# Scratch rows per unit of four heads, stacks awaited per unit, and a memset replaced by a copy

## The edit

The scratch is laid out so that for one unit the four heads' 512 tokens of one part of one row of the heads are 4 KB in one piece; QS and KS1 get the same order. A unit's stack is three transfers of 24 partitions x 4 KB for queries and three for keys, and TensorE waits for one unit. Four units are loaded at the start, then two behind each of T1 to T6. GpSimd writes the ones of V1 and KSB at the start in pieces, as f32 words that hold two bf16 ones; the later memset of KSB is gone, and a transfer of 3 rows x 16 KB copies the ones over what the hidden layer left. RAW moves to the memory of the last chunk. One semaphore per name with running counts takes the place of one for each stage.

```diff
-STACK_BEHIND = ({0: ((1, 0),), 1: ((1, 1),), 2: ((1, 2), (2, 0)), 3: ((2, 1),), 4: ((2, 2), (3, 0)), 5: ((3, 1),), 6: ((3, 2),)},
-                {1: ((1, 0), (1, 1), (1, 2)), 5: ((2, 0), (2, 1)), 6: ((2, 2),), 7: ((3, 0),), 8: ((3, 1),), 9: ((3, 2),)})
+STACK_BEHIND = {1: (4, 5), 2: (6, 7), 3: (8, 9), 4: (10, 11), 5: (12, 13), 6: (14, 15)}
+ONES_PAIR = 1.0 + 0x3F80 / 2.0 ** 23
...
-        RAW = QSA[:, NH * S:2 * NH * S].bitcast(F32)[:, 0:NT * 2 * D].rearrange("p (n w d) -> p n w d", n=NT, w=2)
+        RAW = QSA[:, 3 * NH * CH:4 * NH * CH].bitcast(F32).rearrange("p (n w d) -> p n w d", n=NT, w=2)
...
-        scrQ1 = nc.dram_tensor("scr_q1", [P, 3, B * S], BF16, kind="Internal").ap()
-        scrK1 = nc.dram_tensor("scr_k1", [P, 3, B * S], BF16, kind="Internal").ap()
+        scrQ1 = nc.dram_tensor("scr_q1", [DH, 3, NCH, NH, CH], BF16, kind="Internal").ap()
+        scrK1 = nc.dram_tensor("scr_k1", [DH, 3, NCH, NH, CH], BF16, kind="Internal").ap()
...
-            def stack(dst, scr, by_part, s, parts=range(3)):
-
-                for a in parts:
-                    for c in range(3):
-                        r = DH * (3 * a + c)
-                        load(dst[r:r + DH], scr.rearrange("(h d) q s -> d q h s", h=NH)[:, a if by_part else c], s)
+            def spill(scr, c, parts, s):
+
+                load(scr[:, :, c].rearrange("d q h s -> h d q s"), parts, s)
+
+            def stack(dst, scr, c, g, by_part, s):
+
+                rows = scr[:, :, c, 4 * g:4 * g + 4, :].rearrange("d q h s -> d q (h s)")
+                for a in range(3):
+                    one = rows[:, a].unsqueeze(1).to_broadcast([DH, 3, 4 * CH])
+                    load(dst[3 * DH * a:3 * DH * (a + 1)], one if by_part else rows, s)
...
                 scratch(0)
-                for third in range(3):
-                    stack_third(0, third)
+                for u in range(4):
+                    stack_unit(u)
...
-                        for c, third in STACK_BEHIND[a].get(u, ()):
-                            stack_third(c, third)
+                        for ahead in STACK_BEHIND.get(u, ()):
+                            stack_unit(ahead)
...
             load(Wqkv, A["L1_attn_W_qkv"], "wqkv_in")
+            load(KSB[SHIFT_ROW:ROWS, 0:NH * TK], KSB[SHIFT_ROW:ROWS, NH * TK:2 * NH * TK], "ks_copy")
...
-            pool.memset(KSB[64:96, NH * TK:2 * NH * TK], 1.0).then_inc(sm("ks_ones"), 1)
-            pool.wait_ge(sm("ks_ones"), 1)
-            pool.memset(V1[:, :, :, :], 1.0).then_inc(sm("consts"), 1)
+            pool.wait_ge(sm("consts"), N_CONST)
+            for t in range(TK // P):
+                pool.memset(V1[:, t], 1.0).then_inc(sm("v_ones"), 1)
+            pool.wait_ge(sm("v_ones"), TK // P)
+            for piece in range(KS_PIECES):
+                at = (NH * TK + piece * 2 * CH) // 2
+                pool.memset(KS_ONES[:, at:at + CH], ONES_PAIR).then_inc(sm("ks_ones"), 1)
+            pool.wait_ge(sm("ks_ones"), KS_PIECES)
+            for n in range(TK // P, NT):
+                pool.memset(V1[:, n], 1.0).then_inc(sm("v_ones"), 1)
+            pool.wait_ge(sm("v_ones"), NT)
+            for piece in range(KS_PIECES, 3 * KS_PIECES):
+                at = (NH * TK + piece * 2 * CH) // 2
+                pool.memset(KS_ONES[:, at:at + CH], ONES_PAIR).then_inc(sm("ks_ones"), 1)
+            pool.wait_ge(sm("ks_ones"), 3 * KS_PIECES)
...
-            pool.wait_ge(sm("consts"), N_CONST)
-            pool.wait_ge(sm("xadd2"), NCH)
-            pool.memset(KSB[64:96, :], 1.0).then_inc(sm("ks_ones"), 1)
-            pool.wait_ge(sm("ks_ones"), 2)
...
-                        while stacked < 2 * b + c:
-                            stacked += 1
-                            pe.wait_ge(sm(f"qstack{a}_{stacked}"), 16 * 9)
-                            if a == 1:
-                                pe.wait_ge(sm(f"kstack1_{stacked}"), 16 * 9)
+                        if stacked < step[1]:
+                            stacked = step[1]
+                            pe.wait_ge(sm(f"stack_{stacked % 8}"), 96 * a + (48, 96)[a] * (stacked // 8 + 1))
```

More of the change, by code:

```diff
@@ L42, with before @@
 MASKED = -1e30
+STAGE_COUNTS = {"xn": (16,) * 6, "xtp": (16,) * 6, "xt": (4,) * 6, "y": (16, 0, 16, 16, 16, 16), "xadd": (4, 0, 4, 4, 4, 4),
+                "hidp": (8, 0, 8), "hid": (8, 0, 8), "spread": (8, 0, 8), "hm": (8, 0, 8), "gteq": (2, 0, 2), "rank": (1, 0, 1),
+                "t8p": (4, 0, 4, 4, 0, 4), "t8": (4, 0, 4, 4, 0, 4), "lg": (1, 0, 1, 1, 0, 1), "gsub": (1, 0, 1, 1, 0, 1),
+                "gexp": (1, 0, 1, 1, 0, 1), "sel": (2, 0, 2, 1, 0, 1), "ye": (0, 0, 0, 16, 0, 16), "comb": (0, 0, 0, 16, 0, 16)}
+def before(name, k):
+    return sum(STAGE_COUNTS[name][:k])
 def attention_units():
@@ L239, in macaron_kernel @@
         b2parts = PR[0:E, 3, 2 * P:2 * P + 3 * P // 2].bitcast(BF16).rearrange("p (q d) -> p q d", q=3)
-        scrA = nc.dram_tensor("scr_k0", [P, 3, TK], BF16, kind="Internal").ap()
-        scrQ0 = nc.dram_tensor("scr_q0", [P, 3, B * S], BF16, kind="Internal").ap()
-        scrQ1 = nc.dram_tensor("scr_q1", [P, 3, B * S], BF16, kind="Internal").ap()
-        scrK1 = nc.dram_tensor("scr_k1", [P, 3, B * S], BF16, kind="Internal").ap()
+        scrA = nc.dram_tensor("scr_k0", [DH, 3, 1, NH, TK], BF16, kind="Internal").ap()
+        scrQ0 = nc.dram_tensor("scr_q0", [DH, 3, NCH, NH, CH], BF16, kind="Internal").ap()
+        scrQ1 = nc.dram_tensor("scr_q1", [DH, 3, NCH, NH, CH], BF16, kind="Internal").ap()
+        scrK1 = nc.dram_tensor("scr_k1", [DH, 3, NCH, NH, CH], BF16, kind="Internal").ap()
         PS = [ctx.enter_context(nc.psum_tensor(f"PS{i}", [P, 2 * CH], F32)) for i in range(4)]
@@ L251, in bank @@
             return PS[i // 2][:, (i % 2) * CH:(i % 2 + 1) * CH]
+        KS_PIECES = NH * TK // (2 * CH)
         def score_bank(n):
@@ L282, in ring_base @@
             return 2 * a
-        N_CONST = 4 + 1 + 1 + E + 1
+        N_CONST = 4 + 1 + 1 + E
         @block.sync
@@ L327, in scratch, with stack_unit @@
                 def scratch(c):
-                    here = slice(c * CH, (c + 1) * CH)
                     if a == 0:
                         sp.wait_ge(sm("parts0"), c + 1)
-                        load(scrQ0[:, :, here], PARTS[0], f"scr0_{c}")
+                        spill(scrQ0, c, PARTS[0], f"scr0_{c}")
                         return
                     sp.wait_ge(sm("parts1"), 2 * c + 1)
-                    load(scrQ1[:, :, here], PARTS[0], f"scr1_{2 * c}")
+                    spill(scrQ1, c, PARTS[0], f"scr1_{2 * c}")
                     sp.wait_ge(sm("parts1"), 2 * c + 2)
[L337 to L342, removed]
+                    spill(scrK1, c, PARTS[1], f"scr1_{2 * c + 1}")
+                def stack_unit(u):
+                    b, half, g = units[u]
+                    c = 2 * b + half
                     if a == 0:
                         sp.wait_ge(sm(f"scr0_{c}"), 16)
-                        stack(QS[:, b, :, cols], scrQ0[:, :, here], True, f"qstack0_{c}", (third,))
+                        stack(QS[0:SHIFT_ROW, c, 4 * g:4 * g + 4, :], scrQ0, c, g, True, f"stack_{u % 8}")
                         return
                     sp.wait_ge(sm(f"scr1_{2 * c}"), 16)
-                    stack(QS[:, b, :, cols], scrQ1[:, :, here], True, f"qstack1_{c}", (third,))
+                    stack(QS[0:SHIFT_ROW, c, 4 * g:4 * g + 4, :], scrQ1, c, g, True, f"stack_{u % 8}")
                     sp.wait_ge(sm(f"scr1_{2 * c + 1}"), 16)
-                    sp.wait_ge(sm("ks_ones"), 2)
-                    stack(KS1[:, b, :, cols], scrK1[:, :, here], False, f"kstack1_{c}", (third,))
+                    stack(KS1[0:SHIFT_ROW, c, 4 * g:4 * g + 4, :], scrK1, c, g, False, f"stack_{u % 8}")
                 def shift_rows(u):
@@ L383, in _ @@
             sp.wait_ge(sm("k0_parts"), 1)
-            load(scrA, PARTS[0], "k0_scr")
+            spill(scrA, 0, PARTS[0], "k0_scr")
             sp.wait_ge(sm("k0_scr"), 16)
-            sp.wait_ge(sm("ks_ones"), 1)
-            stack(KS0, scrA, False, "k0_stack")
+            sp.wait_ge(sm("ks_ones"), KS_PIECES)
+            for g in range(NH // 4):
+                stack(KS0[0:SHIFT_ROW, 4 * g:4 * g + 4, :], scrA, 0, g, False, "k0_stack")
             attention_dma(0)
-            sp.wait_ge(sm("xadd2"), NCH)
+            sp.wait_ge(sm("xadd"), before("xadd", 2) + NCH)
             load(Wqkv, A["L1_attn_W_qkv"], "wqkv_in")
+            load(KSB[SHIFT_ROW:ROWS, 0:NH * TK], KSB[SHIFT_ROW:ROWS, NH * TK:2 * NH * TK], "ks_copy")
             attention_dma(1)
             for b in range(B):
-                sp.wait_ge(sm("xadd5"), NCH // B * (b + 1))
+                sp.wait_ge(sm("xadd"), before("xadd", 5) + NCH // B * (b + 1))
                 load(out[b].rearrange("(p j) d -> p j d", j=J), X[:, b * J:(b + 1) * J, :], "stored")
@@ L440, in link @@
                 pool.wait_ge(sm("pool_chain"), pool_chain[0])
-            pool.wait_ge(sm("xn1"), NT)
```

(75 more changed lines are left out.)

62 lines of the change are left out of this document (30 added, 32 removed).

## The program it belongs to

```python
x = L0_attn_queries                                   # 2 x 1024 x 128
x = x + 0.5 * _L0_ffn_ref(_layernorm(x), ...)         # each expert takes its top 512 tokens of 1024
x = x + _L0_attn_ref(_layernorm(x), keys, values, ...)# 16 heads of 8; 512 outside keys and values
x = x + 0.5 * _L0_ffn_ref(_layernorm(x), ...)
x = x + 0.5 * _L1_ffn_ref(_layernorm(x), ...)         # 8 dense experts, top 2 of each token
x = x + _L1_attn_ref(_layernorm(x), ...)              # causal, 16 heads of 8, q and k normalised
x = x + 0.5 * _L1_ffn_ref(_layernorm(x), ...)

# inside the first attention
score = jnp.einsum('bhsd,bhtd->bhst', qh, kh) / jnp.sqrt(jnp.float32(DH))
attn = jax.nn.softmax(score, axis=-1)
a = jnp.einsum('bhst,bhtd->bhsd', attn, vh)
a = jnp.transpose(a, (0, 1, 3, 2)).reshape(q.shape[0], q.shape[1], q.shape[2])
return a + queries
```

## Where the time went without the edit

| what | value |
|---|---|
| median of 3 runs | 1004.32 us (1000.47 to 1007.83) |
| the profiled execution's own time, and its span | 990.83 us, 988.5 us |
| PE, DVE, ACT, POOL busy | 75%, 71%, 38%, 14% |
| mean granted TensorE clock | 0.794 |
| chain that ended last | PE 44%, DVE 36%, DMA 9%, SPq 4% |
| transfers into QSA from scratch, into KSB from scratch | 72 and 45, of 128.0 KB |

### Its profile

The page is one execution under the profiler, slowest core; times in us unless marked ns, Lnnn a source line. Parts: engine busy times, 40 slices in busy tenths (PEclk is TensorE's granted clock), DMA queues, the critical chain, the costliest instruction groups (busy, mean ns, idle before and its releaser), DMA issues.

```text
span 988.5 us, 12084 instructions
## 1 busy us (share of the span) xinstructions
PE 739.7 (75%) x3899; PEld 317.1 (32%) x3899; DVE 699.0 (71%) x1808; ACT 376.5 (38%) x777; POOL 139.3 (14%) x305
## 2 busy tenths in 40 slices
PE   3897198989999837906946028488989989986696
PEld 2564022222222124704423013233333333322542
DVE  7645098779999655496996229588976599923598
ACT  1303026657777713001004001353656765675000
POOL 5002201001010100091000000231111341221000
PEclk9655559889999967556977555886988999999598
DMA  4400414341000000000000531601344300000001
GB/s 110 64 1 9 71 17 66 59 50 29 13 13 13 12 6 1 1 8 0 1 0 16 75 38 45 106 29 38 49 60 55 56 17 8 7 7 11 0 1 42
DMA packets 30789, 29.76 MB, mean 30 GB/s; under 512 B 4984, under 2 KB 28040, under 8 KB 30728
## 3 DMA queue, kind: packets, MB, share of 16 engines
q1 hardware_dynamic: 30728, 29.01, 17.1%
HBM read 18.25 MB, written 6.16 MB: 25 GB/s over the span
## 4 chain that ended last, share of the span: by engine, by line
PE 44%; DVE 36%; DMA 9%; SPq 4%; issue 4%; ACT 3%; POOL 0%; DVEq 0%; ACTq 0%; POOLq 0%
DVE MX L1151 12%; PE PS L747 10%; PE PS L729 9%; PE PS L700 8%; DVE X L1046 6%; SPq L290 4%; DMA KSB<-scr_k 4%; DVE RQ L873 3%; PE PS L500 3%; DMA QSA<-scr_q 3%; PE PS L576 2%; ACT PR L826 2%; DVE XD L1208 2%; DMA XD<-OG 2%; PE PS L579 1%
## 5 line engine op out<-in xcount | busy, mean ns | idle before, releaser
L1151 DVE TENSOR_REDUCE MX<-PS 128x1 f32<-128x512 f32 (+3 forms) x560 | 342.3, 667 | 129.2 <-PE PS L703 72.6
L826 ACT ACTIVATE PR<-PS 128x512 f32<-128x512 f32 (+3 forms) x640 | 302.5, 539 | 290.1 <-PE PS L729 289.0
L700 PE MATMUL PS<-KSB,QSA 72*128 72x512 bf16 (+3 forms) x640 | 234.2, 394 | 113.0 <-DMA KSB<-scr_k 61.3
L729 PE MATMUL PS<-QSA,KSB 75*128 75x512 bf16 (+3 forms) x640 | 220.4, 369 | 7.5 <-ACT PR L826 6.2
L747 PE MATMUL PS<-PR,V 128*16 128x512 f32 (+3 forms) x1280 | 159.3, 565 | 3.3 <-ACT PR L826 1.3
L477 POOL TENSOR_SCALAR_AFFINE_SELECT PR<-PR 128x128 f32<-128x128 f32 x256 | 75.0, 302 | 385.3 <-ACT PR L826 381.2
L700 PEld LDWEIGHTS PS<-KSB,QSA 72*128 72x128 bf16 x640 | 66.8, 105 | 189.1 <-issue 94.8
L729 PEld LDWEIGHTS PS<-QSA,KSB 75*128 75x128 bf16 x640 | 60.9, 101 | 188.7 <-ACT PR L826 126.1
L774 ACT ACTIVATE XD<-PS 128x512 f32<-128x512 f32 x24 | 17.7, 765 | 177.8 <-PE PS L494 177.8
L1046 DVE SCALAR_TENSOR_TENSOR X<-PS,SEL,X 128x128 f32<-128x128 f32 x256 | 71.3, 344 | 3.1 <-PE PS L591 1.4
L494 PE MATMUL PS<-ident,XN 128*128 128x128 f32 x96 | 23.5, 418 | 66.7 <-DVE XN L895 66.7
(11 more groups left out here) (178 smaller groups left out, 637.5 us busy)
## 6 DMA issues: line engine op xcount, KB each, us to landing
QSA<-scr_q SPq DMA_DIRECT2D x72, 128.0 KB
KSB<-scr_k SPq DMA_DIRECT2D x45, 128.0 KB
XD<-OG SPq DMA_DIRECT2D x128, 32.0 KB
scr_q<-XD SPq DMA_DIRECT2D x8, 384.0 KB, 2.9
scr_k<-XN SPq DMA_DIRECT2D x4, 384.0 KB, 3.4
X<-in_L_attn_queries SPq DMA_DIRECT2D x2, 512.0 KB, 3.8
out_x<-X SPq DMA_DIRECT2D x2, 512.0 KB, 2.6
We<-in_L_ffn_We SPq DMA_DIRECT2D x1, 512.0 KB
```

What stands on the lines that cost most here:

```text
L700: mm = pe.matmul(dst[:, o:o + w], QS[0:SHIFT_ROW, b, 4 * g + i, s0:s0 + P], KSof(b)[0:SHIFT_ROW, 4 * g + i, t0:t0 + w], start=True, stop=n ...
L729: pe.matmul(score_bank(n)[:, 0:CH - off], KSof(b)[0:ROWS, 4 * g + i, tt * P:(tt + 1) * P], QS[0:ROWS, b, 4 * g + i, c * CH + off:(c + 1) * ...
L826: act.activation(PR[:, n % NSLOT, off:CH], score_bank(n)[:, 0:CH - off], ACT.Exp)\
L1151: dve.tensor_reduce(MX[:, u % 2, t0 // CH, st, i0:i0 + nh], bank(m % 4)[:, 0:nh * w].rearrange("p (i t) -> p i t", i=nh), AX, ALU.max)\
```

## Measured

New time over old: 0.8882, so faster.

| | before | after |
|---|---|---|
| median, us | 1001.03 (988.69 to 1012.2, 10 runs) | 884.59 (883.18 to 891.23, 10 runs) |
| ratio, with 95% interval | | 0.8882 (0.8842 to 0.8923) |
| profiled execution, and its span | 990.83, 988.5 | 892.01, 890.2 |
| mean granted TensorE clock there | 0.794 | 0.801 |

The ratio and its interval compare the means of the fast executions alone; the ratio of the two medians above is 0.884.

What follows compares the result with a forecast made beforehand. The prediction took the stack transfers as the limit at the attention starts, where TensorE stands still. Savings of 16 + 3.5 + 27 + 12.8 + 25.8 + 4 = 89 us from 1004 gave 915; it forecast 916 us, range 892 to 942.

Steps and rivals of the forecast that it cites:

- the six savings: Gains summed over the kernel: 16 + 3.5 + 27 + 12.8 + 25.8 + 4 = 89 us.
- the transfer rate: Stack loading, second attention: even at the old rate, a quarter lands after about 10 of 39 us.
- 3.5 us for its second wait: First attention: TensorE's second wait for a stack (26.8 less 23.3) gained, 3.5 us.
- The start of attention one, 16 us: First attention's start: unit 0 lands about 4 us after the spill, not 20, gaining 16 us.
- The memset, 25.8 us: Behind the second routed feed-forward: a copy replaces GpSimd's 27.4 us memset, freeing a 25.94 us VectorE operation; 25.8 us gained.
- the pieces at the start, 4 us: Kernel start: short memsets let VectorE through between them; 4 us gained of a 4.55 us operation and its successor.
- The start of attention two, 27 us: Second attention's start: waiting for a quarter gains 27 us, as first exponentials need three units and queued shift rows.
- I expect little else to move: Rest of both attentions: stays bound by TensorE and VectorE, with some gain perhaps lost to shift rows behind transfers.
- The later stall of attention two, 12.8 us: Second attention, second chunk: the 12.8 us wait should vanish, since only two units are loaded at a time.
- 1004 less 89: Whole kernel: the summed gain of 89 us taken from 1004 us, giving 915 us.
- The strongest way to the slower side: Second attention: few DMA engines, 96 transfers need 384 us against some 350, kernel near 1025 us; chance of slower 0.03.

## Afterwards

### Why the prediction was wrong, and what the change did

Measured: 884.6 us, a ratio of 0.888 to the kernel before, where 916 us was forecast with a range from 892 to 942. The sign was right, and each of the six savings was there, but the sum of 89 us was too small against 98 us between the two traces and 116 between the medians. The step that failed is the transfer rate: the forecast let TensorE start after a quarter of a stack but left the transfers at their old pace, which for the second attention gave 27 us. The stack came in at 146 GB/s where it had been 59, and that start gained 35.0 us. The second step that failed is the belief that little else would move in the first attention, with 3.5 us for its second wait; that stretch gained 10.8. The rest of the miss is the basis of the sum, terms read from one trace and taken from a median; all three are below.

**Main cause.** Two separate things stood on the path. First, each attention began with TensorE idle, for 23.3 and 48.5 us, while a whole chunk's stack came in, in the second attention at 59 GB/s. After the change it waits 7.7 and 13.4 us. Transfers cut by unit of four heads do this in two ways: a quarter is enough to start, and the packets no longer fall on the same 8 partitions for as long before going to others. With the whole first chunk awaited but the new transfers kept, the kernel took 904.0 us, 19.4 more, with waits of 15.4 and 24.6 us. With the whole chunk awaited and rows of 1 KB in the order that fills 8 partitions at a time, it took 931.2 us, with waits of 24.4 and 47.6 us, as before the change; rows of 1 KB by themselves cost nothing. Second, one 0.17 us operation of VectorE stood for 25.9 us beside GpSimd's memset of 27.4 us. With the writing of the ones changed alone, the kernel before took 963.7 us, ratio 0.968; with the memset put back the changed kernel took 909.7 us, 25.1 more.

**The 4 KB rows do nothing for the time here.** With rows of 1 KB, and the transfers still cut by unit, the kernel took 883.8 us, though its first stack in attention two came in at 93 GB/s and not 146. The change's own layout of the scratch is not its cause of gain.

Point by point:

- *The start of attention one, 16 us, with the first unit landing 4 us after the spill.* Measured 15.7, by cutting both traces at the spill and at the first maxima. Both halves of the mechanism are in it: with the whole chunk awaited the wait was 15.4 us, between the old 23.3 and the new 7.7.
- *The memset, 25.8 us, and the pieces at the start, 4 us.* Measured 24.1 to 25.1 and 3.8. The operation that stood (423.04 plus 25.94) ended with the memset (421.55 plus 27.40), both at 449.0. The Trainium skill, page SBUF — State Buffer, section "Who interferes with whom", has it so: `tensor_scalar` can take the port pair that VectorE shares with GpSimd, and the second to ask is blocked for the whole instruction of the first. The traces agree: 25.9 us beside the long memset, 0.46 us beside the short pieces.
- *The start of attention two, 27 us.* Measured 35.0. This step failed. It counted a quarter of the stack at the old rate, about 10 us after the spill where the whole took 39, which can give 29 us at most, and settled on 27 because the first exponentials need three units and the shift rows (the row maxima on their way into the stack) queued behind four. But the stack came at 146 GB/s, all four units were issued 15 us after the spill, and the exponentials followed the first maxima by 25.8 us, as they had before by 26.6. The whole gain of the start was passed on.
- *"I expect little else to move" in attention one, 3.5 us for the second wait.* Measured 10.8. This step failed too. There were two stalls, not one: 3.5 us for a stack until 170.9 us, and one of 4.6 us until 212.0 us that the list of waits put down to VectorE. VectorE itself stood 5.7 us for the output heads' transfer, which was issued in the one queue behind stack transfers and landed 8.9 us later. From the timeline of the kernel before:

```profile
170.92 0.61 PE L700 MATMUL PS<-KSB,QSA 72*128 72x512 bf16 x1 [3.47 <-DMA QSA<-scr_q]
210.46 0.95 DVE L1206 RECIPROCAL XD<-XD 128x128 f32<-128x128 f32 x1 [5.70 <-DMA XD<-OG]
212.02 0.61 PE L700 MATMUL PS<-KSB,QSA 72*128 72x512 bf16 x1 [4.64 <-DVE MX L1151]
```

  And behind each stall TensorE ran at a lower granted clock. Windows of the kernel before, the last three numbers being granted clock, DMA share and GB/s:

```profile
164.00:171.00 7.00, 3.53 (x20) 1.01 (x19) 4.44 (x10) 3.75 (x7) 1.76 (x2) 1.00 0.57 69
171.00:180.00 9.00, 9.00 (x32) 2.07 (x32) 4.57 (x7) 3.58 (x6) 0.00 (x0) 0.50 0.33 44
205.00:212.00 7.00, 2.38 (x14) 0.52 (x12) 1.54 (x3) 2.24 (x5) 0.00 (x0) 0.99 0.57 74
212.00:220.00 8.00, 7.96 (x28) 1.82 (x30) 6.75 (x13) 3.88 (x8) 0.00 (x0) 0.58 0.17 22
```

  TensorE was idle for half of 164 to 171 us at a granted 1.00, and then ran all of 171 to 180 us at 0.50 (1.2 of 2.4 GHz); much the same again from 205. Neither stall is there after the change. The two stalls are 8.1 of the 10.8 us; that the clock is the other 2.7 fits, but no run isolates it.
- *The later stall of attention two, 12.8 us.* This term was 4 us too large. The stall is gone, but the stretch from first maxima to last score shrank by 8.8 us only. The changed kernel's trace has its own stretches at a low clock there:

```profile
660.00:680.00 20.00, 18.79 (x162) 7.68 (x163) 13.94 (x29) 14.55 (x38) 9.98 (x36) 1.00 0.03 8
680.00:700.00 20.00, 19.05 (x95) 6.22 (x92) 14.26 (x25) 8.91 (x22) 5.70 (x20) 0.57 0.06 15
```

  At granted 1.00 TensorE did 162 matmuls in 18.8 us, at 0.57 it did 95 in 19.1. That this ate the missing 4 us fits, but no run isolates it.
- *1004 less 89.* The terms came from one execution of 990.83 us and were taken from a median of 1004. Between the two traces the change is 98.3 us; between the medians, 116.4. The profiled execution of before lay 10.2 us below its median and that of after 7.4 above. This 18 us is more than all the mis-sized terms come to (9 us net: 8.0 and 7.3 too small, 4.0 and 1.7 too large). Which execution was profiled is chance. The scatter of before, 988.7 to 1012.2 us, shrank to 883.2 to 891.2, and it stayed wide (954.3 to 984.5) when only the writing of the ones was changed. So it goes with the old stacks, though the changed kernel with the memset put back still spread over 12 us. By what path it varies is not settled. The kernel with only the ones changed had a later stall of 21.6 us in an execution 10 us above its median, and then 30 us at a granted 0.50; but the kernel before had 12.8 us in its trace of 990.8 us and 17.6 in one of 983.3.
- *The strongest way to the slower side, rows spread over so few DMA engines that a 96 KB transfer takes 4 us, ending near 1025 us.* Its 1025 does not follow from its own terms: 34 us more in the second attention (384 less 350), and the 49 us gained outside it, would give about 989. It did not come: the share of busy DMA engines stayed at 0.56, and a 96 KB transfer left every 0.4 to 0.7 us.

### What to carry to other kernels

Before a stack of copies is loaded, cut it so that the first user has its part first, and try another order of the transfers over the partitions; both came here from one cut, and longer rows added nothing. Look for an operation that lasts a hundred times its sisters and ends with an instruction of GpSimd: that instruction is the price, and cutting it in pieces or moving it to a DMA takes it off. And when a sum is read from one execution, take it from that execution's time, and widen the range by how far that lies from the median; a stall that is removed may give more than its length (attention one, 10.8 us for two stalls of 8.1) or less (attention two, 8.8 for 12.8). Look for further stalls behind the one that the list names: of these 8.1 us only 3.5 had been counted.

### What the runs showed of the hardware

- 1 KB packets, 8 partitions to a transfer: 62 GB/s when four 32 KB transfers in a row fill the same 8 partitions, 93 GB/s when consecutive ones go to other partitions (there the issue was the limit). From share and rate in the two windows a packet kept a DMA engine busy for about 155 ns in the first order and 60 in the second, both estimates. With 128 packets to a transfer of 128 KB it was 59 GB/s in one stretch and 88 in another of the same trace. The Trainium skill, page SBUF — State Buffer, section "Door 1: The DMA port swizzle", has four neighbouring partitions on one port, and 27.2 GB/s for a port; two ports for 8 aligned partitions would give 54 GB/s, an estimate from that page. The 59 and 62 GB/s lie near it, but 88 lies well above, so two ports at a time cannot be all of it. The runs show the order's effect, not the port itself.
- The same section has bandwidth depend on how many ports the partitions of a transfer reach. The transfers of 24 partitions here went at 146 GB/s, near what six ports would give (163, an estimate from that page). But small transfers to 8 partitions each reached 93 GB/s as well, when their neighbours in the queue went to other partitions.
- Issuing a transfer took SyncE 0.34 us with 8 partitions (nine in 3.06 us) and 0.41 to 0.72 us with 24 (three in 1.23 us for keys, three in 2.15 us for queries, whose source is a broadcast). With 1 KB rows that issue rate, not the DMA engines (share 0.37), was the limit.
- Stalls of TensorE of 3.5 and 4.6 us at a granted clock of 1.00 and 0.99 were followed by 9 us at 0.50 and 8 us at 0.58, near the lower of its two levels (1.2 of 2.4 GHz).
- A GpSimd memset of 27.4 us held one VectorE `tensor_scalar` of 0.17 us for 25.9 us, in two kernels, while statistics operations ran at full speed beside it; beside memsets of 0.48 us such an operation took 0.46 us.
